# The second attention by steps of four heads, on four 32-row and four 32-column blocks of TensorE

**Profiler page.** The page is one execution under the profiler, slowest core; times in us unless marked ns, Lnnn a source line. Parts: engine busy times, 40 slices in busy tenths (PEclk is TensorE's granted clock), DMA queues, the critical chain, the costliest instruction groups (busy, mean ns, idle before and its releaser), DMA issues. The chain is left out here.

```text
span 2059.7 us, 38356 instructions
## 1 busy us (share of the span) xinstructions
PE 1769.7 (86%) x11552; PEld 1342.3 (65%) x11553; DVE 794.3 (39%) x2137; ACT 896.1 (44%) x3370; POOL 680.7 (33%) x766
## 2 busy tenths in 40 slices
PE   7579999999859988888844999999947788669999
PEld 5346666666637777777734999999934545446666
DVE  6545555555523445554521000000034566631111
ACT  1156666666626656666612444444423233321110
POOL 3445555555513454445541111111124433300000
PEclk9799999999979989999966999999977789879999
DMA  5322222222100001011014555555553111000000
GB/s 172 134 64 61 63 61 62 62 63 63 49 30 1 25 23 64 23 64 64 16 57 161 180 180 180 179 180 180 178 164 72 33 37 32 8 23 8 16 15 23
DMA packets 81780, 158.06 MB, mean 77 GB/s; under 512 B 27264, under 2 KB 64448, under 8 KB 73232
## 3 DMA queue, kind: packets, MB, share of 16 engines
q1 hardware_dynamic: 69600, 137.38, 21.4%
q0 software_dynamic: 7760, 13.54, 2.1%
q10 hardware_dynamic: 4352, 6.29, 0.8%
HBM read 101.42 MB, written 17.98 MB: 58 GB/s over the span
## 5 line engine op out<-in xcount | busy, mean ns | idle before, releaser
L419 ACT ACTIVATE arena<-bank,arena 96x96 f32<-96x96 f32 x1024 | 329.9, 333 | 143.3 <-DVE arena L410 82.6
L431 POOL TENSOR_TENSOR arena<-arena 96x384 f32<-96x384 f32 x256 | 217.1, 851 | 216.4 <-DVE arena L426 216.2
L410 DVE TENSOR_REDUCE arena<-bank 96x4 f32<-96x384 f32 x256 | 135.7, 550 | 328.9 <-PE bank L541 181.8
L1453 PE MATMUL bank<-arena 128*128 128x128 f32 x1760 | 207.7, 277 | 0.0
L419 ACT ACTIVATION_READ_ACCUMULATOR arena<-bank,arena 96x1 f32 x1024 | 204.5, 200 | 0.0
L1453 PEld LDWEIGHTS bank<-arena 128*128 128x128 f32 x1760 | 203.2, 194 | 0.1
L1465 PE MATMUL bank<-arena 128*128 x880 | 198.9, 379 | 0.0
L709 POOL TENSOR_TENSOR arena<-arena 128x384 f32<-128x384 f32 x128 | 127.0, 998 | 183.9 <-PE bank L541 141.2
L1465 PEld LDWEIGHTS bank<-arena 128*128 128x128 f32 x880 | 163.1, 190 | 19.9
L1536 DVE TENSOR_TENSOR arena<-bank,arena 128x256 f32<-128x256 f32 x55 | 23.3, 424 | 392.8 <-PE bank L1465 392.8
L1421 POOL DMA_INDIRECT arena<-norm_rows,arena x55 | 52.4, 953 | 355.8 <-DMA arena<-token_list 355.8
(11 more groups left out here) (212 smaller groups left out, 2818.3 us busy)
## 6 DMA issues: line engine op xcount, KB each, us to landing
arena<-in_W1b SPq DMA_DIRECT2D x55, 1028.0 KB, 4.7
arena<-arena SPq DMA_DIRECT2D x512, 48.0 KB, 2.0
arena<-in_W SPq DMA_DIRECT2D x8, 1024.0 KB, 7.0
expert_rows<-arena SPq DMA_DIRECT2D x55, 128.0 KB, 1.7
arena<-in_patches SPq DMA_DIRECT2D x8, 768.0 KB, 4.3
arena<-arena ACTq DMA_DIRECT2D x16, 384.0 KB, 2.9
arena<-arena SPq DMA_DIRECT2D x16, 384.0 KB, 3.2
norm_rows<-arena SPq DMA_DIRECT2D x8, 384.0 KB, 3.0
```

Source lines behind the costliest of these rows:

```text
L410: nc.vector.tensor_reduce(mx[:, n % RING, :], sc, AX_X, ALU.max, negate=True).then_inc(att_max, 1)
L419: last = nc.scalar.activation(prob[:, s, b, :], rs.bank(n)[0:T, b * T:(b + 1) * T], ACT.Exp, bias=mx[:, s, b:b + 1], accum_out=sm[:, s, b: ...
L431: nc.gpsimd.tensor_tensor(prob[:, s], prob[:, s], inv[:, s, :].unsqueeze(2).broadcast_to([T, GB, T]), ALU.mult).then_inc(att_norm, 1)
L1453: last = nc.tensor.matmul(r1.bank(m)[:, j * P:(j + 1) * P], W1s[:, s % AHEAD, at:at + P], xT[:, s % 2, k, :], start=(k == 0), stop=(k == K ...
```

**Starting point.**

| what | value |
|---|---|
| time, median of 3 runs | 2072.01 us |
| the profiled execution's own time | 2061.49 us |
| its span | 2059.7 us |
| TensorE busy in the span | 1769.7 us (86%) |
| ScalarE busy | 896.1 us (44%) |
| VectorE busy | 794.3 us (39%) |
| GpSimd busy | 680.7 us (33%) |
| mean granted clock of TensorE | 0.919 |

**Computes.**

```python
q, k, v = split(h @ Wq + bq), split(h @ Wk + bk), split(h @ Wv + bv)
att = jnp.einsum('bhqd,bhkd->bhqk', q, k) / jnp.sqrt(hd)
att = softmax(where(causal, att, -inf))
y = jnp.einsum('bhqk,bhkd->bhqd', att, v)        # then y @ Wp + bp, residual, layernorm
logits = flat @ gate_W + gate_b
top_v, top_i = jax.lax.top_k(logits, TOP_K)      # experts run on the chosen tokens
```

**Patch.** The heads are taken four at a time. The keys are written twice by ScalarE, once for the even and once for the odd heads of each 32-row block, with the mask as the scale; VectorE masks nothing. The scores of four heads are four bf16 causal matmuls and then sixteen f32 matmuls that contract 32 rows each, consecutive ones on different row blocks and into different banks. The values of four heads likewise go to four different 32-column blocks of one bank, even and odd heads accumulating over two steps. Scores have four banks, transposes and values one each. Of four transposed heads ScalarE copies one out and VectorE three. Stages lag by steps: transposes one step, values two, the output projection and layernorm of a group run in the next group, its routing in the one after that. The projections of the first half of the next group are made in the last step of a group.

```diff
-        rs = ring(2, 2, NH)
-        rt = ring(4, 2, NH)
-        rv = ring(6, 2, NCH)
+        rs = ring(2, ROWS, NH)
+        rt = ring(6, 1, NH)
+        rv = ring(7, 1, KD)
...
-                def scores(g, n):
-                    pe.wait_ge(kmasked, NH * g + n + 1)
-                    rs.wait_free(pe, g, n)
-                    nc.tensor.matmul(rs.bank(n)[0:T, 0:GT], identb, causalb.rearrange("p b k -> p (b k)"),
-                                     start=True, stop=False)
+                def scores(g, q):
...
+                    for r in range(ROWS):
+                        rs.wait_free(pe, g, ROWS * q + r)
+                        nc.tensor.matmul(rs.bank(r)[0:T, 0:GT], identb, causalb.rearrange("p b k -> p (b k)"),
+                                         start=True, stop=False)
                     for b in range(GB):
                         cols = slice(b * T, (b + 1) * T)
-                        last = nc.tensor.matmul(rs.bank(n)[0:T, cols], qT[:, n // HC, cols],
-                                                kmask[:, n % 2, cols], start=False, stop=(b == GB - 1))
-                    rs.fill(last, n)
+                        for r in range(ROWS):
+                            rows = slice(r * 2 * DM, (r + 1) * 2 * DM)
+                            last = nc.tensor.matmul(rs.bank(r)[0:T, cols], qT[rows, m, cols], kT[rows, m, par, cols],
+                                                    start=False, stop=(b == GB - 1))
+                            if b == GB - 1:
+                                rs.fill(last, r)
...
+                def values(g, q):
...
+                    pe.wait_ge(rt.drained[0], rt.before(g, ROWS * q + ROWS - 1) + 1)
+                    for b in range(GB):
+                        for r in range(ROWS):
                             last = nc.tensor.matmul(
+                                rv.bank(m)[r * 2 * DM:(r + 1) * 2 * DM, b * T:(b + 1) * T], V2[:, m, b, r, par, :],
+                                probT2[:, (ROWS * q + r) % RING2, b * T:(b + 1) * T],
+                                start=(par == 0 and b == 0), stop=(par == 1 and b == GB - 1))
...
+                def step(g, s, p1, p2, more):
...
+                    if before:
+                        gt, qt = quad_of(g, s - 1)
+                        turned(gt, qt, 0)
+                    scores(g, s)
+                    if s == 0:
+                        gate(g - 2, (rp, g, GATE)) if p2 else skip(g, [GATE])
+                    if s == 1:
+                        prefix(g - 2, (rp, g, PREFIX)) if p2 else skip(g, [PREFIX])
+                    if earlier:
+                        values(*quad_of(g, s - 2))
+                    if before:
+                        turned(gt, qt, 1)
+                    if s == 0:
+                        values_rows(g, 0, V0)
+                    elif s == 1:
+                        queries_keys(g, 1, 1, (rp, g, K1))
+                    elif s == 2:
+                        output(g - 1, 0, (rp, g, WP)) if p1 else skip(g, [WP])
                     else:
+                        queries_keys(g + 1, 0, 0, (rp, g, Q0)) if more else skip(g, [Q0])
...
-                    nc.vector.tensor_scalar(kmask[:, n % 2, :], kT[:, n // HC, :], c2["hmask"][:, n % HC:n % HC + 1],
-                                            None, ALU.mult).then_inc(kmasked, 1)
...
+                def keys(m, item):
...
+                    for par in range(2):
+                        last = nc.scalar.activation(kT[:, m, par, :], r_.bank(i)[:, 0:GT], ACT.Identity,
+                                                    bias=kscale[:, par, m:m + 1], scale=c2["hmask"][:, par:par + 1])
+                    r_.drain(last, i)
```

More of the change, by code:

```diff
@@ L812, in program @@
         qT = work.take([P, KD, GT])
-        kT = work.take([P, KD, GT])
-        kmask = work.take([P, 2, GT])
-        V2 = work.take([T, GB, NCH, 2, 2 * DM])
+        kT = work.take([P, KD, 2, GT])
+        kscale = work.take([P, 2, KD])
+        V2 = work.take([T, KD, GB, ROWS, 2, 2 * DM])
         yT = work.take([P, KD, GT])
+        prob2 = work.take([T, RING2, GB, T])
+        probT2 = work.take([T, RING2, GT])
+        mx2 = work.take([T, RING2, GB])
+        sm2 = work.take([T, RING2, GB])
+        inv2 = work.take([T, RING2, GB])
         c2 = {n: work.take(sh) for n, sh in (
-            ("hmask", [P, HC]), ("causal", [T, T]), ("bpb", [T, D]),
+            ("hmask", [P, 2]), ("causal", [T, T]), ("bpb", [T, D]),
             ("gateW", [P, KD, E]), ("gateb", [T, E]), ("tri", [T, T]))}
@@ L838, in program @@
         zeros_i = work.take([P, LIST // P])
-        (w2_loaded, slab_loaded, q_ready, k_ready, kmasked, y_cols, bp_added, zz_stored, h_stored,
-         gate_lg, gate_chain, gate_gap, gate_exp, gate_oh, pos_ready, scattered, list_zero, projected, t2) = (
+        (w2_loaded, slab_loaded, bp_added, zz_stored, h_stored,
+         gate_lg, gate_chain, gate_gap, gate_exp, gate_oh, pos_ready, scattered, list_zero, t2) = (
             sem(n) for n in (
-                "w2_loaded", "slab_loaded", "q_ready", "k_ready", "kmasked", "y_cols", "bp_added",
-                "zz_stored", "h_stored", "gate_lg", "gate_chain", "gate_gap", "gate_exp", "gate_oh",
-                "pos_ready", "scattered", "list_zero", "projected", "t2"))
+                "w2_loaded", "slab_loaded", "bp_added", "zz_stored", "h_stored",
+                "gate_lg", "gate_chain", "gate_gap", "gate_exp", "gate_oh",
+                "pos_ready", "scattered", "list_zero", "t2"))
         places_free = sem("places_free")
[L849 to L854, removed]
-        rs = ring(2, 2, NH)
-        rt = ring(4, 2, NH)
-        rv = ring(6, 2, NCH)
[L859 to L869, removed]
+        QUADS_G = NH // ROWS
+        GATE, V0, Q1, PREFIX, K1, V1, WP, Q0, K0, LNO = 0, 1, 2, 3, 4, 5, 6, 8, 9, 10
+        TAIL_GATE, TAIL_PREFIX, TAIL_WP, TAIL_LN, LAST_GATE, LAST_PREFIX = 0, 1, 2, 4, 6, 7
+        ra = ring(0, 2, 2, groups=1)
+        rp = ring(0, 2, 12)
+        rf = ring(0, 2, 8, groups=1)
+        rs = ring(2, ROWS, NH)
+        rt = ring(6, 1, NH)
+        rv = ring(7, 1, KD)
         GC = 15
@@ L923, in _, with queries_keys @@
             def _(pe):
-                def scores(g, n):
-                    pe.wait_ge(kmasked, NH * g + n + 1)
-                    rs.wait_free(pe, g, n)
-                    nc.tensor.matmul(rs.bank(n)[0:T, 0:GT], identb, causalb.rearrange("p b k -> p (b k)"),
-                                     start=True, stop=False)
+                def queries_keys(g, x, m, item):
+                    r_, gg, i = item
+                    r_.wait_free(pe, gg, i)
+                    for k in range(KD):
+                        last = nc.tensor.matmul(r_.bank(i)[:, 0:GT], wB[("wq2", "wk2")[x]][:, k, m * P:(m + 1) * P],
+                                                hnT[:, k, g, :], start=(k == 0), stop=(k == KD - 1))
+                    r_.fill(last, i)
@@ new lines, in values_rows @@
+                def values_rows(g, m, i):
+                    if m == 0:
+                        pe.wait_ge(slab_loaded, 16 * g + 16)
+                    rp.wait_free(pe, g, i)
+                    for b in range(GB):
+                        for k in range(KD):
+                            last = nc.tensor.matmul(rp.bank(i)[0:T, b * P:(b + 1) * P], slab[:, k, b * T:(b + 1) * T],
+                                                    wB["wv2"][:, k, m * P:(m + 1) * P],
+                                                    start=(k == 0), stop=(k == KD - 1))
+                    rp.fill(last, i)
@@ new lines, in scores @@
+                def scores(g, q):
+                    m, par = q // 2, q % 2
+                    if q == 0 and isinstance(g, int) and g == 0:
+                        for i in range(2):
+                            ra.wait_drained(pe, 0, i)
+                    elif q == 0:
+                        rp.wait_drained(pe, g - 1, Q0)
+                        rp.wait_drained(pe, g - 1, K0)
+                    elif q == 2:
+                        rp.wait_drained(pe, g, Q1)
+                        rp.wait_drained(pe, g, K1)
+                    for r in range(ROWS):
+                        rs.wait_free(pe, g, ROWS * q + r)
+                        nc.tensor.matmul(rs.bank(r)[0:T, 0:GT], identb, causalb.rearrange("p b k -> p (b k)"),
+                                         start=True, stop=False)
@@ L950, in gate, with turned @@
-                def gate(g, last_):
+                        for r in range(ROWS):
[4 more added lines that the diff above has]
+                                rs.fill(last, r)
+                def turned(g, q, r):
+                    n = ROWS * q + r
+                    pe.wait_ge(att_norm, seq2(g, n) + 1)
+                    rt.wait_free(pe, g, n)
+                    for b in range(GB):
+                        last = nc.tensor.transpose(rt.bank(n)[0:T, b * T:(b + 1) * T], prob2[:, n % RING2, b, :],
```

(269 more changed lines are left out.)

270 lines of the change are left out of this document (98 added, 172 removed).

**Estimate beforehand.** TensorE bounds the kernel where the change acts; afterwards the other engines and the chain from scores through exponentials decide. Eight groups save about 100 us, the end gives back some 10: 2068 - 90 = 1978 us, range 1930 to 2030.

**Effect.** Faster: a run takes 3.3% less time than it did.

The median of four runs is 1996.14 us (1986.95 to 2002.1), against 2073.56 us of the kernel before: ratio 0.9671, 95% interval 0.9607 to 0.9735. The profiled execution took 1997.92 us, its span is 1996.1 us, 63.6 us less than before.

The account below looks back on a forecast made before the run.

Parts of the forecast that it names:

- half of 22.5 us a group: TensorE's score products and values, 22.5 us a group: different array quarters overlap by half, taking 11 us, leaving about 36 us.
- a chain: Four heads' scores wait for this step's exponentials, 5.3 us, then 2.5 us of scores, 0.55 us first maximum, hand-overs.
- 9 us at best: A step of four heads: exponentials, next scores, first maximum and hand-overs, without delay from routing work.
- 10.5 on average with routing: A step of four heads, with routing work on VectorE and GpSimd in some steps: 10.5 us expected.
- 42 a group: A group of four sequences: 42 us at 10.5 us a step, where it took 54.6 us.
- the strongest way to end slower: Quarters do not overlap, TensorE waits and its granted clock falls from 0.97; 57 us a group, 2095 us; slower 0.07.
- one more group's routing: End of the stage: one more group's routing after the last scores gives back some 10 us.
- 100 were forecast: Eight groups of the stage together save about 100 us, before the end gives some back.

**Why the prediction was right.**

**Main cause.** The kernel went from 2073.56 to 1996.14 us, ratio 0.9671 (0.9607 to 0.9735), chiefly because matmuls on different blocks of TensorE now overlap. With the two inner loops swapped, so that the same instructions come block after block, the kernel took 2046.4 us: 50.3 of 70.6 us of gain were gone, and a group with full routing took 54 us again instead of 47. Swapping only the scores' loops gave back 24.5 us, only the values' 14.4 us. What the other 20 us are made of no run separates.

**The size of the overlap.** The prediction took half of 22.5 us a group, 11 us. The trace has 15.7 us: four heads' score products fell from 2.7 to 0.86 us, their values from 2.9 to 0.80 us, four times a group. The Trainium skill, "TensorE: Matmul & The Clock Gate", section "Measured speedup vs the span model", gives 3.07x for four row blocks, by which, an estimate, some 15 us would go; the trace agrees in the sum, though with the loops swapped the same shapes show only 2.5x (2.11 to 0.86) and 2.35x (1.88 to 0.80) for the order itself. The other part is that a record got cheaper even without an overlapping neighbour (2.7 to 2.11 us, 2.9 to 1.88 us); no run shows why.

**The step.** The prediction let a chain set the step, from scores through exponentials to the next scores: 9 us at best, 10.5 on average with routing, 42 a group (a step is four heads, a group four steps). Over the first seven groups the mean is 43.3 us (604.36 to 907.61 us). The 42 was right as a mean and wrong in its reason. The third step, which has no routing on TensorE or VectorE, took 8.15 to 8.24 us, near the 9, but the runs show another limit there: TensorE waits in it for only 0.74 us, for a copy by VectorE, and when the values alone were made slower, by 1.08 us, it took 9.23 us in the groups with full routing, although the values are not in that chain. With scores and values both slower, by 2.33 us, it took 10.47 us in most of them. So TensorE's own work in order sets this step, and the price of the chain came out near by luck. Groups with the full routing took 46.5 to 47.9 us (first step 14.8 to 17.6 us, second 11.5 to 12.9), the early groups 37 to 40.

**What took the difference.** It was foreseen only as the strongest way to end slower: waits let TensorE's granted clock fall. It did, from 0.97 to 0.80 to 0.89 in the middle groups. A second loss was not foreseen: in the first step of three of these four groups TensorE stood still for 4.7, 5.5 and 6.1 us, until GpSimd got to a multiplication behind its wait for the scattered token numbers. Moving GpSimd's wait out of the boundary between groups took these stops away and still gave only 1 us (1995.07 us). In three of the four middle groups the first step kept 14.0 to 14.7 us, now because its matmuls ran at half clock, 1.2 GHz (32 score product records 1.61 us instead of 0.93); in the one group that kept a clock of 0.96 it took 9.3 us, and that group took 41.6 us beside three of 47. So in that kernel half clock cost about 5 us a group. With useless matmuls in TensorE's waits besides, the clock was 0.92 to 1.00, the groups took 41.0 to 45.1 us and the kernel 1973.93 us. The 42 us of the prediction is thus near what a group takes without the stop and at full clock. In the changed kernel itself, how much of the 5 us that its middle groups lie above the 42 is the stop and how much half clock stays open. The Trainium skill, "TensorE: Matmul & The Clock Gate", section "Loop structure matters more than you think", says that the loop nest settles whether matmuls stay warm; these groups agree only in part, for with the wait moved the same nest gave 0.96 in one group and 0.85 in its neighbours. VectorE's routing work, placed in front of the copies that TensorE waits for, keeps the second step at 12.5 us also at full clock; no run took it away, so its price is open.

**The end of the stage.** This term was mis-sized: 10 us were allowed for one more group's routing, 21.4 us came (90.9 against 69.5 us from the last scores to the first gather). 10.3 us of it is one place: the last group's layernorm waits while GpSimd scatters the numbers of the group before and waits for them to land.

**The sum.** The forecast started from 2068 us, 5.6 us under the median of the kernel before. In the trace, the stretch from the first projection to the last scores fell from 432.6 to 351.1 us, 81.5 us, where 100 were forecast, and the end gave back 21.4 instead of 10. The two errors have the same sign, and the measured 1996 us lies above the forecast 1978 us, inside 1930 to 2030.

**What to carry to other kernels.**

Order matmuls that use a quarter of the array so that neighbours lie on different quarters: here the order alone was worth 50 us. Once such a change leaves TensorE waiting, read the granted clock by stretches before looking for the wait to remove: moving one wait away gave 1 us, because half clock took its place, and keeping the engine busy through its waits gave 21 us more. A pipeline that lags by one more group pays for it at the end, in the chain that the lagging engine puts in front of the last group.

**What the runs showed of the hardware that was not expected.**

An idle engine can be worth filling: 26 useless 32-column matmuls in a group raised the granted clock of three of the four middle groups from 0.85 or 0.86 to 0.92, and these groups became shorter by 1.9 to 3.2 us.

A small operation of VectorE can stretch beside a long addition of GpSimd. VectorE's timeline in a group's first step, where GpSimd's addition ran from 871.67 to 874.02 us:

```profile
872.23 0.17 DVE L1106 RECIPROCAL arena<-arena 96x4 f32<-96x4 f32 x1
872.31 1.74 DVE L1137 CAST arena<-arena 96x8 uint32 x1
```

The cast of 8 columns ends with the addition; in three groups of this trace, where no such addition runs beside it, it takes 0.14 us. The reciprocal before it kept its 0.17 us. The Trainium skill, "SBUF — State Buffer", section "SBUF: two separate sides", has the two engines share one port pair and calls it an exclusive lock; the cast's row fits that. In the same step a copy of VectorE stood still for 2.38 us and started at 869.38 us, as GpSimd's first addition behind its wait for the scatter did (869.37 us):

```profile
869.38 0.55 DVE L1111 COPY arena<-bank 96x384 f32<-96x384 f32 x1 [2.38 <-remote]
```

There are five such stops of VectorE in the fourth to eighth groups, of 1.1 to 2.5 us, some 9 us in all; what held it is not settled.
